# Graph layer on one core: far rows fetched in seven gathers a step of 1,536 nodes, three and a half slots to each range of 768

### What does this kernel compute?

```python
h = jnp.maximum(_layernorm(x, axis=-1), 0.0)
messages = h[src] @ W + b
out = jax.ops.segment_sum(messages, dst, num_segments=num_nodes)
deg = jax.ops.segment_sum(jnp.ones((dst.shape[0],)), dst, num_segments=num_nodes)
x = x + out / jnp.clip(deg, 1.0, None)[:, None]
```

### What was edited?

The lists are read for ranges of 768 nodes, two windows each: 448 entries, three full slots of 128 and 64 more. The 64 of both ranges of a step share a seventh slot, one in its lower and one in its upper 64 partitions. Of a range's slots the first covers nodes of the first window alone (the first 120 columns of each of the three tiles), the second both windows (from column 56 on in the first, up to 88 in the second), the third the second window, and the half slot its columns from 78 on. The even window (bank 0) gets two products of hits, of 360 and 216 columns; the odd one three, of 264, 384 and 150 columns, the last with 64 rows. More tests in the first part check that the far edges fall into these bounds. The first part works on two blocks of 66 ranges where there were three of 88 windows.

```diff
-SLOTS = 2
+PAIR = 2 * WINDOW
 GROUP = 4
-SKIP = 56
+PAIRS_STEP = GROUP // 2
+FULL = 3
+SHARED = FULL * PAIRS_STEP
+HALF = P // 2
+PACKED = FULL * P + HALF
+
+END0 = 120
+SKIP1 = 56
+END1 = 88
+SKIP3 = 78
+FAR_SLOTS = ((0, 1), (2, SHARED), (3, 4), (5,))
 DVE_COPY = 1
 RING = 3
-TABLE_ROWS = 88
+TABLE_ROWS = 66
+TESTS = 6
...
+    GS = SHARED + 1
     LN = GT + GS
-    LATE = P - SKIP
+    MID0 = TILES * (P - SKIP1)
+    MID1 = TILES * END1
+    FAULTS = 3 + BLOCKS * TESTS
+    TURNS = 2 * (FULL + PAIRS_STEP)
...
                 for k in range(0, GS, 2):
-                    last = dve.bn_stats(stats[:, r, GT + k:GT + k + 2, :].rearrange("p k c -> p (k c)"),
-                                        rows[:, :, k:k + 2])
+                    pair = rows[:, :, k:k + 2] if k + 1 < GS else rows[:, :, k:k + 1].to_broadcast([P, D, 2])
+                    last = dve.bn_stats(stats[:, r, GT + k:GT + k + 2, :].rearrange("p k c -> p (k c)"), pair)
                 return last
...
+            def compare(out, nodes, r, slot):
+                return dve.tensor_scalar(out, nodes, far_n[:, r, slot:slot + 1], None, ALU.is_equal)
+
             def early_hits(r, w):
-                dve.tensor_scalar(hit0[:, r, w], node_no[:, :, :], far_n[:, r, SLOTS * w:SLOTS * w + 1], None,
-                                  ALU.is_equal)
+                a, bank = divmod(w, 2)
+                if bank == 0:
+                    compare(hit0[:, r, a], node0[:, :, :], r, FULL * a)
+                elif a == 0:
+                    compare(hit3[:, r], node3[:, :, :], r, SHARED)
 
             def late_hits(r, w):
-                dve.tensor_scalar(hit1[:, r, w], node_late[:, :, :], far_n[:, r, SLOTS * w + 1:SLOTS * w + 2],
-                                  None, ALU.is_equal).then_inc(hits_ready, 1)
+                a, bank = divmod(w, 2)
+                if bank == 0:
+                    last = compare(hit1[:, r, a], node1[:, :], r, FULL * a + 1)
+                else:
+                    last = compare(hit2[:, r, a], node2[:, :, :], r, FULL * a + 2)
+                last.then_inc(hits_ready, 1)
...
                     for w in range(GROUP):
-                        for t in range(SLOTS):
-                            k = GT + w * SLOTS + t
-                            act.activation(h[:, r, k, 0:D], x_far[:, r, w * SLOTS + t, :], ACT.Relu,
+                        for slot in FAR_SLOTS[w]:
+                            k = GT + slot
+                            act.activation(h[:, r, k, 0:D], x_far[:, r, slot, :], ACT.Relu,
                                            bias=L[:, 2, k:k + 1], scale=L[:, 1, k:k + 1])
...
+                    for t in range(FULL):
+                        pe.transpose(ps[:, 4 + kind, t * TABLE_ROWS:(t + 1) * TABLE_ROWS],
+                                     wedge[:, g, kind, t * P:(t + 1) * P],
                                      ident[0:TABLE_ROWS, 0:TABLE_ROWS]).then_inc(turned, 1)
+
+                    pe.transpose(ps[0:HALF, 4 + kind, FULL * TABLE_ROWS:(FULL + 1) * TABLE_ROWS],
+                                 wedge[:, g, kind, FULL * P:PACKED],
+                                 ident[0:TABLE_ROWS, 0:TABLE_ROWS]).then_inc(turned, 1)
...
-                pe.matmul(ps[0:A, w, 0:WINDOW], h[:, r, GT + w * SLOTS, :], hit0[:, r, w].rearrange("p t n -> p (t n)"),
-                          start=False, stop=False)
-                pe.matmul(ps[0:A, w, 0:WINDOW].rearrange("p (t n) -> p t n", t=TILES)[:, :, SKIP:],
-                          h[:, r, GT + w * SLOTS + 1, :], hit1[:, r, w],
-                          start=False, stop=True).then_inc(z_ready, 1)
+                a, bank = divmod(w, 2)
+                Z = ps[0:A, w, 0:WINDOW].rearrange("p (t n) -> p t n", t=TILES)
+                k = GT + FULL * a
+                if bank == 0:
+                    pe.matmul(Z[:, :, 0:END0], h[:, r, k, :], hit0[:, r, a], start=False, stop=False)
+                    pe.matmul(Z[:, :, SKIP1:], h[:, r, k + 1, :],
+                              hit1[:, r, a, 0:MID0].rearrange("p (t n) -> p t n", t=TILES),
+                              start=False, stop=True).then_inc(z_ready, 1)
+                else:
+                    mine = slice(a * HALF, (a + 1) * HALF)
+                    pe.matmul(Z[:, :, 0:END1], h[:, r, k + 1, :],
+                              hit1[:, r, a, MID0:].rearrange("p (t n) -> p t n", t=TILES), start=False, stop=False)
+                    pe.matmul(Z[:, :, :], h[:, r, k + 2, :], hit2[:, r, a], start=False, stop=False)
+                    pe.matmul(Z[:, :, SKIP3:], h[mine, r, GT + SHARED, :], hit3[mine, r],
+                              start=False, stop=True).then_inc(z_ready, 1)
```

More of the change, by code:

```diff
@@ L65, in gnn_layer @@
     BACK = STEPS * STEP - N
[L66 to L71, removed]
+    PAIRS = STEPS * PAIRS_STEP
+    BLOCKS = PAIRS // TABLE_ROWS
+    BLOCK_STEPS = TABLE_ROWS // PAIRS_STEP
+    assert BLOCKS * TABLE_ROWS == PAIRS and STEPS % RING == 0
+    LIST_ROWS = 126 * 401
     assert LIST_ROWS >= FAR + PACKED + 1
     GT = GROUP * TILES
-    GS = GROUP * SLOTS
+    GS = SHARED + 1
     LN = GT + GS
-    LATE = P - SKIP
+    MID0 = TILES * (P - SKIP1)
+    MID1 = TILES * END1
+    FAULTS = 3 + BLOCKS * TESTS
+    TURNS = 2 * (FULL + PAIRS_STEP)
     EDGE_TILES = E // EDGE_ROWS
@@ L93, in gnn_layer @@
         later = sb("later", [P, P])
-        node_no = sb("node_no", [P, TILES, P])
-        node_late = sb("node_late", [P, TILES, LATE])
+        node0 = sb("node0", [P, TILES, END0])
+        node1 = sb("node1", [P, MID0 + MID1])
+        node2 = sb("node2", [P, TILES, P])
+        node3 = sb("node3", [P, TILES, P - SKIP3])
         Waug = sb("Waug", [A, A])
@@ L99, in gnn_layer @@
         dump_row = sb("dump_row", [P, 1])
-        zeros = sb("zeros", [P, 800])
+        zeros = sb("zeros", [P, 802])
         c_pool = sem("c_pool")
@@ L108, in gnn_layer @@
         far_n = sb("far_n", [P, RING, GS])
-        stats = sb("stats", [P, RING, LN, 3])
+        stats = sb("stats", [P, RING, LN + 1, 3])
         ln = sb("ln", [P, RING, 3, LN])
         h = sb("h", [P, RING, LN, A])
-        hit0 = sb("hit0", [P, RING, GROUP, TILES, P])
-        hit1 = sb("hit1", [P, RING, GROUP, TILES, LATE])
+        hit0 = sb("hit0", [P, RING, PAIRS_STEP, TILES, END0])
+        hit1 = sb("hit1", [P, RING, PAIRS_STEP, MID0 + MID1])
+        hit2 = sb("hit2", [P, RING, PAIRS_STEP, TILES, P])
+        hit3 = sb("hit3", [P, RING, TILES, P - SKIP3])
         zT = sb("zT", [A, GROUP, WINDOW])
@@ L169, in gnn_layer @@
         gap = early_sb("gap", [SEG_ROWS, 2, SEGS])
-        faults = early_sb("faults", [P, 10])
+        faults = early_sb("faults", [P, FAULTS + 1])
         signs = early_sb("signs", [TABLE_ROWS, BLOCKS, SEGS * SEG_ROWS], mybir.dt.bfloat16)
@@ L184, in gnn_layer @@
         wedge = early_sb("wedge", [TABLE_ROWS, BLOCKS, 2, PACKED + 1])
-        wtest = early_sb("wtest", [TABLE_ROWS, BLOCKS, 4])
+        wtest = early_sb("wtest", [TABLE_ROWS, BLOCKS, TESTS])
         dst_loaded = sem("dst_loaded")
@@ L389, in _ @@
             pool.tensor_scalar(rev_pos[:, :], rev_pos[:, :], float(1 << SRC_BITS), None, ALU.mult).then_inc(c_pool, 1)
-            link(pool.tensor_scalar(late[:, :], base[:, :], float(WINDOWS - GROUP), float(-BACK), ALU.is_ge, ALU.mult))
+            link(pool.tensor_scalar(late[:, :], base[:, :], float(PAIRS - PAIRS_STEP), float(-BACK), ALU.is_ge,
+                                    ALU.mult))
             pool.wait_ge(p_chain, C)
-            link(pool.tensor_scalar(base[:, :], base[:, :], float(WINDOW), None, ALU.mult))
+            link(pool.tensor_scalar(base[:, :], base[:, :], float(PAIR), None, ALU.mult))
             pool.wait_ge(p_chain, C)
@@ L409, in _ @@
                       allow_small_or_imprecise_dtypes=True).then_inc(c_pool, 1)
-            pool.iota(node_no[:, :, :], [[1, TILES], [TILES, P]], base=0, channel_multiplier=0,
+            pool.iota(node0[:, :, :], [[1, TILES], [TILES, END0]], base=0, channel_multiplier=0,
                       allow_small_or_imprecise_dtypes=True).then_inc(c_pool, 1)
-            pool.iota(node_late[:, :, :], [[1, TILES], [TILES, LATE]], base=TILES * SKIP, channel_multiplier=0,
+            pool.iota(node1[:, 0:MID0].rearrange("p (t n) -> p t n", t=TILES), [[1, TILES], [TILES, P - SKIP1]],
+                      base=TILES * SKIP1, channel_multiplier=0,
                       allow_small_or_imprecise_dtypes=True).then_inc(c_pool, 1)
+            pool.iota(node1[:, MID0:].rearrange("p (t n) -> p t n", t=TILES), [[1, TILES], [TILES, END1]],
+                      base=WINDOW, channel_multiplier=0,
+                      allow_small_or_imprecise_dtypes=True).then_inc(c_pool, 1)
+            pool.iota(node2[:, :, :], [[1, TILES], [TILES, P]], base=WINDOW, channel_multiplier=0,
+                      allow_small_or_imprecise_dtypes=True).then_inc(c_pool, 1)
+            pool.iota(node3[:, :, :], [[1, TILES], [TILES, P - SKIP3]], base=WINDOW + TILES * SKIP3,
```

(68 more changed lines are left out.)

### What does the profiler show before the change?

How to read it: one execution, slowest core, us unless ns; L and a number is a source line. 1 busy time by engine, 2 the same in 40 slices (tenths; PEclk the granted TensorE clock), 3 DMA queues, 4 the chain that set the end, 5 groups by cost and what they waited for, 6 DMA issues and landing times.

```text
span 764.7 us, 15088 instructions
## 1 busy us (share of the span) xinstructions
PE 583.3 (76%) x3472; PEld 468.1 (61%) x3472; DVE 638.7 (84%) x2693; ACT 587.9 (77%) x1602; POOL 551.8 (72%) x584
## 2 busy tenths in 40 slices
PE   2001389988888888888888888888888888888997
PEld 2000267776666676766667666666667666766775
DVE  7984578898888888988888898888888897988885
ACT  3100478888888889888888888888888887988886
POOL 4377777777777777777777777777777777777760
PEclk9555599999999999999999999999999999999999
DMA  7013145555555655555556555655566555555552
GB/s 220 8 36 97 39 129 161 143 158 147 160 149 162 163 157 149 148 149 148 159 162 162 149 148 159 159 135 162 162 162 156 149 153 162 144 150 162 162 141 79
DMA packets 91548, 108.91 MB, mean 142 GB/s; under 512 B 14261, under 2 KB 81845, under 8 KB 91530
## 3 DMA queue, kind: packets, MB, share of 16 engines
q1 hardware_dynamic: 72630, 79.11, 32.2%
q0 software_dynamic: 18480, 28.41, 19.6%
q10 hardware_dynamic: 420, 1.21, 0.5%
HBM read 67.85 MB, written 40.81 MB: 142 GB/s over the span
## 4 chain that ended last, share of the span: by engine, by line
POOL 64%; issue 21%; DVE 7%; PE 3%; DMA 3%; ACT 1%; POOLq 0%; SPq 0%; DVEq 0%; ACTq 0%
POOL x_far L481 63%; DVE key L594 2%; DVE found L589 2%; DMA x_far<-in_x_dram,src_table 2%; POOL wpairs L468 1%; ACT h L936 1%; PE ps L1000 1%; PE ps L1013 1%; PE ps L998 1%; PE ps L1002 1%; DMA e_next<-in_dst_dram 1%; DVE stats L707 0%; DMA packed<-pairs,rank_i 0%; DVE far L566 0%; ACT h L930 0%
## 5 line engine op out<-in xcount | busy, mean ns | idle before, releaser
L481 POOL DMA_INDIRECT x_far<-in_x_dram,src_table x528 | 510.9, 968 | 160.9 <-issue 159.7
L936 ACT ACTIVATE h<-x_in,ln 128x96 f32<-128x96 f32 x792 | 308.7, 454 | 0.0
L998 PE MATMUL ps<-ident,h 128*97 128x128 f32 x792 | 146.7, 295 | 108.6 <-ACT h L936 107.8
L1013 PEld LDWEIGHTS ps<-Waug,zT 97*128 97x128 f32 x1584 | 222.7, 196 | 5.6
L1000 PE MATMUL ps<-hit,h 128*97 128x384 f32 x528 | 219.8, 499 | 0.0
L930 ACT ACTIVATE h<-x_far,ln 128x96 f32<-128x96 f32 x528 | 215.5, 457 | 5.3 <-DVE ln L743 2.8
L1013 PE MATMUL ps<-Waug,zT 97*128 97x97 f32 x1584 | 218.4, 275 | 0.0
L773 DVE SCALAR_TENSOR_TENSOR y<-ps,recip,x_in 128x96 f32<-128x96 f32 x792 | 189.1, 305 | 0.2
L998 PEld LDWEIGHTS ps<-ident,h 128*97 128x97 f32 x792 | 97.3, 168 | 129.3 <-ACT h L936 85.4
L707 DVE BATCH_NORM_STATS2 stats<-x_far 128x6 f32<-128x192 f32 x264 | 76.0, 350 | 85.2 <-DMA x_far<-in_x_dram,src_table 85.1
L1002 PE MATMUL ps<-hit,h 128*97 128x216 f32 x528 | 143.3, 354 | 0.0
(11 more groups left out here) (109 smaller groups left out, 172.0 us busy)
## 6 DMA issues: line engine op xcount, KB each, us to landing
x_in<-in_x_dram SPq DMA_DIRECT2D x132, 288.0 KB, 3.5
out_dram<-y SPq DMA_DIRECT2D x132, 288.0 KB
x_far<-in_x_dram,src_table POOLq DMA_INDIRECT x528
packed<-zeros ACTq DMA_DIRECT2D x3, 393.8 KB
e_dst<-in_dst_dram SPq DMA_DIRECT2D x1, 525.0 KB, 4.8
e_src<-in_src_dram SPq DMA_DIRECT2D x1, 525.0 KB, 5.6
packed<-pairs,rank_i POOLq DMA_INDIRECT x12, 3.2
wpairs<-packed,start_i POOLq DMA_INDIRECT x9, 3.4
```

The source lines that it names most:

```text
L481: pool.indirect_dma_start(out=x_far[:, r, t, :], out_offset=None, in_=x, in_offset=bass.IndirectOffsetOnAxis(ap=src_table[:, s, t:t + 1], ...
L936: done = act.activation(h[:, r, k, 0:D], x_in[:, r, w, t * D:t * D + D], ACT.Relu, bias=L[:, 2, k:k + 1], scale=L[:, 1, k:k + 1])
L998: pe.matmul(ps[0:A, w, t * P:(t + 1) * P], h[:, r, w * TILES + t, :], ident[:, :], start=(t == 0), stop=False, is_transpose=True)
L1013: last = pe.matmul(ps[:, 4 + w, t * A:(t + 1) * A], zT[:, w, t * P:(t + 1) * P], Waug[:, :], start=True, stop=True)
```

### How fast was the old version?

| | |
|---|---|
| three executions | 770.16 us median (766.07 to 771.68) |
| profiled execution | 766.44 us; its span 764.7 us |
| busy in the span | VectorE 638.7, ScalarE 587.9, TensorE 583.3, GpSimd 551.8 us |
| gathers of far rows | 528, 510.9 us busy, 159.7 us idle ahead of them put down to issue |
| chain that ended last | GpSimd 64%, issue 21%, VectorE 7%, TensorE 3%, DMA 3% |
| mean granted clock of TensorE | 0.931 |

### What did the forecast say?

GpSimd's gathers were taken to bound the steady part; one fewer in each of 66 steps, at 9.05 us a step, saves 75 us and fewer list reads 3 us: 770 - 78 = 692 us, range 680 to 712.

### Did it help?

Faster: a run takes 7.8% less time than it did.

The changed kernel takes 708.69 us (median of 4 runs, 708.40 to 709.58) against 768.12 us before: a ratio of 0.922, with a 95% interval of 0.918 to 0.927. The profiled execution took 708.48 us.

What follows compares the result with a forecast made beforehand.

Steps and rivals of the forecast that it cites:

- 9.05 us a step: Steady steps after the change: seven gathers at 8.9 us plus unhidden stretches of low TensorE clock; 66 x 1.13 = 75 us saved.
- TensorE at 8.5 us a step: TensorE's four windows: 7.9 us a step, plus 0.6 us for the changed columns of hit products.
- half-height operand: Odd windows' extra product, in the slower case: with it a step stretches past 10.2 to 10.6 us, giving 796 us.
- stretches of low TensorE clock: In the steady steps: 0.3 us of slack no longer hides each one, so 9.05 us a step was taken over 8.9.
- VectorE was given 8.6 us a step: VectorE's step without its 1.45 us wait is 8.7 us; seven compares for eight make it 8.6 us.
- ScalarE 8.5: ScalarE's step: at most 8.9 us, less one far slot of 0.41 us, so 8.5 us.
- Three reads of the packed lists fewer: Ahead of the steps: six reads replace nine at 1.3 us each; longer tests eat part, leaving 3 us saved.

### Why was the prediction right, and which term was mis-sized?

**The cause of the gain was foreseen and holds.** The prediction said that the gathers bound the kernel before, at 1.27 us each and eight a step, and that the one taken away would come off the path until another engine became the limit. The kernel fell from 768.1 to 708.7 us. With an eighth gather put back into each step of the changed kernel, its rows read by nobody, the time was 776.5 us: the one gather of eight is the whole gain, 67.8 us, and the rest of the change gives back some 9 us of it. The gain is no larger because TensorE became the new limit, at 9.24 us a step. The wait of the far statistics for their gathers fell from 85.1 to 5.7 us in the span.

**The step length was foreseen within 0.2 us, and the reason given for it missed.** The prediction said 692 us, from 9.05 us a step; the steps took 9.24 us. It held TensorE at 8.5 us a step, under the gathers' 8.9 us, and that is the term that was mis-sized: TensorE takes 9.25 us, without any idle time between 200 and 600 us, and is the new limit. The windows of 384 nodes come in pairs; the second of a pair, the odd one, gets three products of hits, the last with 64 rows. By the time of its columns an odd window would last 2.31 us, and it lasts 2.69 us. The 0.38 us between them are the price of the product with 64 rows among products with full height: its weights were not loaded before it began (the load path stood idle 0.57 us and then started together with the product), and the full-height weights behind it waited likewise. With that product at 128 rows and nothing else changed, the odd window took 2.32 us and the kernel 693.8 us. That is where 14.9 us of the expected gain went. The "half-height operand" was named in the prediction, as a way to a loss, with no price of its own. That TensorE's step came out only 0.2 us above the 9.05 us foretold for the gathers, and the time within the range of 680 to 712 us, is luck: the limit was not the one foreseen.

The Trainium skill has a rule for this cost in "TensorEngine Tiling (Array Packing)", section Key Properties: changing the tiling mode, not just the tile, drains TensorE, and 64 rows are another mode than 128. The trace agrees: loads are held at both changes of height and not between the two instructions of the 64-row product (the second load starts at 404.15 us, its product at 404.27). The two changes together cost 0.38 us, 2 x 66 times in the kernel.

**The gathers' own limit was sized well, for another reason than the one given.** The prediction put the steps at 9.05 us where the gathers bind: 7 x 1.27 = 8.9 us, and the rest for stretches of low TensorE clock that the others could no longer hide. With the 64-row product at full height the steps take 9.03 us, and VectorE waits 18.4 us for the gathers between 200 and 600 us. But no such stretch is there: the granted clock is 1.00 over these 400 us, as it is in the changed kernel from 104 to 684 us. The gathers themselves follow one another at 1.29 us and not 1.27 (983 ns each, 968 before), and 7 x 1.29 is the 9.03 us. That the two additions came out alike is luck. In the changed kernel as it stands the gathers do not bind: with six a step instead of seven it took 707.4 us, and GpSimd waited 77.4 us in 400 for buffers to come free.

**The other engines were sized well.** VectorE was given 8.6 us a step and ScalarE 8.5. With six gathers a step and the 64-row product at full height the steps take 8.64 us, and of 400 us TensorE shows no idle time, VectorE is busy 397 and ScalarE 388: 8.6 us a step for VectorE and 8.4 for ScalarE. TensorE's windows, 1.94 and 2.32 us without the change of height, make 8.5 us for four. So all three lie near the 8.5 to 8.6 us foretold once the change of height is gone.

**The part ahead of the steps went the other way.** Three reads of the packed lists fewer were to bring 3 us. The first far statistics came 1.6 us later (83.22 for 81.64). The first part of the chain there, in the kernel after (start us, us, what):

```profile
61.06 4.75 DMA wpairs<-packed,start_i
65.83 1.10 DVE wpairs L683
66.96 1.10 DVE wpairs L685
...
72.50 1.76 POOL x_far L507
```

The first gather's row on GpSimd shows the wait ahead of it:

```profile
72.50 1.76 POOL L507 DMA_INDIRECT x_far<-in_x_dram,src_table  x1 [6.70 <-DVEq L727]
```

Before, GpSimd read the lists without a gap up to the first gather, so that each read counted. Now it was done with the reads at 65.8 us and stood idle for 6.70 us, since the chain went by the entries of the first block, which landed 1.5 us later than before (VectorE took them up at 65.83 instead of 64.33), and by VectorE, whose sums of 898 numbers take 1.10 us each where those of 514 took 0.69. So the first gather started at 72.50 and not at 70.30; one gather fewer in step 0 gave some of it back. Behind the last far statistics the span lasts 22.8 us, 20.6 before; the cause of that is open. Of the 58.1 us by which the span fell, the steps make up 62.0, and these two ends take back 1.6 and 2.3.

### What carries over to other kernels?

Where one engine sets the step, price the change as the lesser of two numbers: what leaves that engine, and what the second engine has in hand after its own added work; here a gather of 1.27 us a step came off and 0.95 us arrived. On TensorE the columns are not the whole price: in a stream of full-height products look at what one with fewer rows does to the weight loads, and compare it with the same product at full height before taking it for half the work. Here the full height was measured with the other range's hits left in, so its sums are not the kernel's; the other rows' hits would have to be zeros, and what writing them costs VectorE was not measured. An experiment that shows no gain from easing one engine (six gathers, 1.2 us) tells only who binds now; eased together with the binding one it was worth 26.8 us.

### What did the runs show of the hardware?

- A product of fp32 with 64 rows and 150 columns, between products of 128 and 97 rows, took 0.43 us from start to start, and 0.26 us with 128 rows. Fewer rows made it slower here; its first load and the next full-height load are held until their products start, and the load of its second instruction is not. In the Trainium skill, "TensorE: Matmul & The Clock Gate", section Why this matters for your kernels, a single product of 32 rows is said to take the same time as one of 128; here the product with fewer rows cost more, and the measurement decides for a product inside such a stream. Which of the two halves of the partitions it uses made no difference: the odd windows of one step took 405.24 - 402.55 = 2.69 and 409.86 - 407.18 = 2.68 us.
- GpSimd's gathers mostly take 0.94 us each, but in the kernel after about one of seven takes 1.45 us, beside VectorE's copy and compares:

```profile
399.57 0.94 POOL L507 DMA_INDIRECT x_far<-in_x_dram,src_table  x1 [0.30 <-issue]
400.82 1.45 POOL L507 DMA_INDIRECT x_far<-in_x_dram,src_table  x1 [0.30 <-issue]
402.58 0.94 POOL L507 DMA_INDIRECT x_far<-in_x_dram,src_table  x1 [0.30 <-issue]
```

```profile
400.85 0.61 DVE L769 TENSOR_SCALAR hit<-node,far_n 128x150 f32<-128x150 f32 x2
...
401.87 0.64 DVE L769 TENSOR_SCALAR hit<-node,far_n 128x480 f32<-128x480 f32 x1
```

VectorE's compare of 480 columns is longer too: 549 ns on average between 200 and 600 us, and 460 ns with six gathers a step. This made the gathers look like the limit: 7 x 1.25 + 0.5 = 9.25 us is also TensorE's step. The run with six gathers shows that they were not. Why the stretch comes to just the difference was not tested; that gathers fall into step with VectorE, whose pace TensorE sets, is a guess. The Trainium skill, "GPSIMD Engine Reference", section Key points, has GpSimd share its SBUF interfaces with VectorE, with contention where VectorE's instruction is in a 2-port perf mode or reads two inputs from SBUF. The overlap above is in keeping with that; no trace here shows in which mode the compares ran, and no run took them away.
